# Writing a transformer block's result by row scatters on GpSimd in place of plain stores on SyncE

### What does this kernel compute?

```python
B, T, C = x.shape                    # 8, 512, 128
x = x + layernorm(attention(layernorm(x)))      # 16 heads, masked in chunks of 64
xf = layernorm(x)
weights, idx = gate(xf)              # 16 experts in 4 groups, 2 are chosen
h = silu(xf @ We1 + be1) * (xf @ We3 + be3)     # 64 hidden channels of each expert
y = sum over experts of combine * (h @ We2 + be2)
z = (silu(xf @ ws1 + bs1) * (xf @ ws3 + bs3)) @ ws2 + bs2
x = x + layernorm(y + z)
```

### What was edited?

SyncE no longer stores the result. GpSimd writes it by indirect DMAs, one for each tile of 128 tokens: each of 128 rows of 512 bytes goes to the row of the output whose number stands in `row_of`, which GpSimd fills once by an iota. The tile 0 of a batch is sent after unit 8 of the next batch, the tiles 1 to 3 after units 0 to 2 of the batch behind that. The four tiles of the last batch are sent one after another at the end, and the tiles 1 to 3 of the one before it just ahead of the last inversion of the deviation. The loop of GpSimd over the batches is written out.

```diff
+        row_of = sb("row_of", [P, B * NT], mybir.dt.int32)
...
-            def store_out(b):
-                sp.wait_ge(out_ready, b + 1)
-                sp.dma_start(out_dram[:, batch_of(b, NT), :], out_sb).then_inc(stored, 16)
-
...
             with sp.Fori(0, B // 2 - 2) as i:
-                store_out(i * 2)
                 load_xf(i * 2 + 3, 1)
-                store_out(i * 2 + 1)
                 load_xf(i * 2 + 4, 0)
-            store_out(B - 4)
             load_xf(B - 1, 1)
-            for b in range(B - 3, B):
-                store_out(b)
-            sp.wait_ge(stored, 16 * B + 1)
+            sp.wait_ge(stored, 16 * NT * B)
...
                 dve.wait_ge(y_normed, b + 1)
-                dve.wait_ge(stored, b * 16 + 1)
+                if not (isinstance(b, int) and b == 0):
+                    dve.wait_ge(stored, b * (16 * NT))
                 nc.vector.tensor_tensor(out_sb, y_n, xall[:, batch_of(b, NT), :], ALU.add).then_inc(out_ready, 1)
...
+            def store_tile(b, t):
+
+                pool.wait_ge(out_ready, b + 1)
+                n = b * NT + t
+                nc.gpsimd.indirect_dma_start(out, bass.IndirectOffsetOnAxis(ap=row_of[:, n:n + 1], axis=0),
+                                             out_sb[:, t, :], None).then_inc(stored, 16)
+
             def expert_batch(b):
                 for p in range(NP):
                     hidden_lower(b, p)
-                    if p == 4 and not (isinstance(b, int) and b == 0):
+                    if p == 4 and b > 0:
                         inverse_deviation(3, b - 1)
+                    if p == NP - 1 and b > 0:
+                        store_tile(b - 1, 0)
+                    if p < NT - 1 and b > 1:
+                        store_tile(b - 2, p + 1)
...
-            expert_batch(0)
-            expert_batch(1)
-            with pool.Fori(2, B) as b:
+            nc.gpsimd.iota(row_of[:, :], [[P, B * NT]], channel_multiplier=1).then_inc(rows_numbered, 1)
+            pool.wait_ge(rows_numbered, 1)
+            for b in range(B):
                 expert_batch(b)
+            for t in range(1, NT):
+                store_tile(B - 2, t)
             inverse_deviation(3, B - 1)
+            for t in range(NT):
+                store_tile(B - 1, t)
```

More of the change, by code:

```diff
@@ L267, in block_kernel @@
         wait_carrier = [sem("wait_carrier_dve"), sem("wait_carrier_pool")]
-        out_ready, stored = sem("out_ready"), sem("stored")
+        out_ready, stored, rows_numbered = sem("out_ready"), sem("stored"), sem("rows_numbered")
         def bank_of(number):
@@ L291, in block_kernel @@
         x_dram = x.rearrange("(n p) c -> p n c", p=P)
-        out_dram = out.rearrange("(n p) c -> p n c", p=P)
         @block.sync
@@ L298, in _ @@
             sp.sem_inc(xf_saved, 1)
-            sp.sem_inc(stored, 1)
             sp.dma_start(xall[:, 0:NT, :], x_dram[:, 0:NT, :]).then_inc(x_first, 16)
@@ L1376, in expert_batch @@
                     hidden_lower(b, p)
-                    if p == 4 and not (isinstance(b, int) and b == 0):
+                    if p == 4 and b > 0:
                         inverse_deviation(3, b - 1)
-                    if isinstance(b, int) and (b, p) == (1, 0):
+                    if p == NP - 1 and b > 0:
+                        store_tile(b - 1, 0)
+                    if p < NT - 1 and b > 1:
+                        store_tile(b - 2, p + 1)
+                    if (b, p) == (1, 0):
                         inverse_deviation(1, LAST)
-                    if isinstance(b, int) and (b, p) == (1, 1):
+                    if (b, p) == (1, 1):
                         add_x(LAST)
-                    if isinstance(b, int) and (b, p) == (1, 3):
+                    if (b, p) == (1, 3):
                         inverse_deviation(2, LAST)
-            expert_batch(0)
-            expert_batch(1)
-            with pool.Fori(2, B) as b:
+            nc.gpsimd.iota(row_of[:, :], [[P, B * NT]], channel_multiplier=1).then_inc(rows_numbered, 1)
+            pool.wait_ge(rows_numbered, 1)
+            for b in range(B):
                 expert_batch(b)
+            for t in range(1, NT):
+                store_tile(B - 2, t)
             inverse_deviation(3, B - 1)
+            for t in range(NT):
+                store_tile(B - 1, t)
 _OUT = ((B, T, C), "float32")
```

### What did one profiled run look like?

How to read it: one execution, slowest core, us unless ns; L and a number is a source line. 1 busy time by engine, 2 the same in 40 slices (tenths; PEclk the granted TensorE clock), 3 DMA queues, 4 the chain that set the end, 5 groups by cost and what they waited for, 6 DMA issues and landing times.

```text
span 653.3 us, 12439 instructions
## 1 busy us (share of the span) xinstructions
PE 596.8 (91%) x3688; PEld 389.6 (60%) x3688; DVE 474.3 (73%) x949; ACT 361.6 (55%) x641; POOL 305.6 (47%) x449
## 2 busy tenths in 40 slices
PE   2589999999999999999999999878998879999993
PEld 2355556556556656656656656445876557787772
DVE  3685666886876867877876778894687986767764
ACT  2056666666556656666666666544456345555451
POOL 5713534534633632642642543442474435656553
PEclk9678999999989989999999999969999999999997
DMA  8320210220220210221221223000102011011001
GB/s 270 86 42 15 51 34 16 53 64 15 51 63 5 57 34 32 50 43 36 48 44 36 48 44 102 2 29 4 34 1 81 0 49 49 2 48 48 16 0 33
DMA packets 20717, 28.35 MB, mean 43 GB/s; under 512 B 4272, under 2 KB 9040, under 8 KB 20560
## 3 DMA queue, kind: packets, MB, share of 16 engines
q1 hardware_dynamic: 20688, 28.00, 17.6%
HBM read 9.11 MB, written 6.29 MB: 24 GB/s over the span
## 4 chain that ended last, share of the span: by engine, by line
PE 69%; DVE 13%; POOL 5%; issue 5%; ACT 4%; DMA 1%; SPq 1%; POOLq 0%; ACTq 0%; DVEq 0%
PE ps_b L470 13%; PE ps_o L486 12%; PE ps_a L437 10%; PE ps_a L440 4%; PE ps_a L397 4%; DVE negmax L934 4%; PE ps_a L399 4%; PE ps_a L398 4%; PE ps_m L496 2%; POOL km L1371 2%; DVE after L901 2%; PE ps_o L397 2%; PE ps_o L398 2%; PE ps_o L399 2%; POOL rstd L1251 2%
## 5 line engine op out<-in xcount | busy, mean ns | idle before, releaser
L747 ACT ACTIVATE pt<-ps_b 128x512 f32<-128x512 f32 (+1 forms) x352 | 191.5, 558 | 129.7 <-PE ps_b L470 125.7
L934 DVE TENSOR_REDUCE negmax<-ps_a 128x2 f32<-128x1024 f32 (+2 forms) x192 | 196.9, 1040 | 49.1 <-PE ps_a L440 47.1
L470 PE MATMUL ps_b<-qd,km 104*128 104x256 f32 (+3 forms) x512 | 169.5, 391 | 5.4 <-ACT pt L747 4.3
L1371 POOL TENSOR_TENSOR km<-pt,km 128x512 fp32r<-128x512 f32 x72 | 92.9, 1291 | 91.8 <-ACT km L838 90.8
L470 PEld LDWEIGHTS ps_b<-qd,km 104*128 104x128 f32 x512 | 86.2, 197 | 75.8 <-ACT pt L747 36.9
L437 PE MATMUL ps_a<-km,qd 96*128 96x512 f32 (+1 forms) x352 | 116.2, 405 | 10.6 <-DMA km<-qk_split 7.4
L1274 POOL TENSOR_SCALAR_AFFINE_SELECT pt<-pt 64x512 f32<-64x512 f32 x128 | 88.4, 690 | 76.5 <-ACT pt L747 56.7
L486 PE MATMUL ps_o<-pt,vaug 128*32 128x512 f32 (+3 forms) x1024 | 100.9, 470 | 0.9 <-POOL pt L1279 0.9
L831 ACT ACTIVATE pt<-ps_a,b13c 128x512 f32<-128x512 f32 x72 | 49.4, 688 | 63.1 <-PE ps_a L399 62.2
L1168 DVE SCALAR_TENSOR_TENSOR pt<-ps_a,b13c,pt 128x512 f32<-128x512 f32 x64 | 47.8, 747 | 35.8 <-PE ps_b L615 31.1
L437 PEld LDWEIGHTS ps_a<-km,qd 96*128 96x128 f32 x352 | 64.1, 201 | 15.8 <-issue 7.5
(11 more groups left out here) (151 smaller groups left out, 863.4 us busy)
## 6 DMA issues: line engine op xcount, KB each, us to landing
qd<-qk_split SPq DMA_DIRECT2D x32, 128.0 KB
km<-qk_split SPq DMA_DIRECT2D x128, 32.0 KB
qd<-qk_split SPq DMA_DIRECT2D x32, 64.0 KB
km<-qk_split SPq DMA_DIRECT2D x128, 16.0 KB
xfT_kept<-xfs_hi SPq DMA_DIRECT2D x8, 256.0 KB, 2.1
xfT_kept<-xfs_lo SPq DMA_DIRECT2D x8, 256.0 KB, 2.2
xfT_hi<-xfT_kept SPq DMA_DIRECT2D x8, 256.0 KB, 3.1
xfT_lo<-xfT_kept SPq DMA_DIRECT2D x8, 256.0 KB, 3.3
```

Of the source, the lines that this page charges most:

```text
L470: last = nc.tensor.matmul(bank[:, i * width:i * width + width], km[0:ROWS_SHIFTED, g, j, P * k:P * k + P], qd[0:ROWS_SHIFTED, g, 0:width], ...
L747: nc.scalar.activation(pt[:, k, heads[0]:heads[0] + len(heads), T - width:T], src, ACT.Exp).then_inc(exps_done, 1)
L934: nc.vector.tensor_reduce(negmax[:, g % 2, t, heads[0]:heads[0] + len(heads)], src, AX.X, ALU.max, negate=True).then_inc(maxes_done, 1)
L1371: nc.gpsimd.tensor_tensor(h_lo[p % 3], hbuf[p % 3], h_hi[p % 3].bitcast(F32), ALU.subtract).then_inc(h_split, 1)
```

### What were the times without the change?

| | |
|---|---|
| time, median of two runs | 653.91 us |
| the profiled execution's own time | 655.15 us |
| its span | 653.3 us |
| PE (TensorE) busy | 596.8 us, 91% of the span |
| DVE (VectorE) busy | 474.3 us, 73% |
| ACT (ScalarE) busy | 361.6 us, 55% |
| POOL (GpSimd) busy | 305.6 us, 47% |
| PE in the chain of work that ended last | 69% |
| DMA queue q1, of the hardware kind | 20688 packets, 28.00 MB, 17.6% of 16 engines |

### What did the forecast say?

TensorE was taken to set the expert stage's time, with SyncE's plain stores off the path except the last. Sum: 653.9 + 0.7 (stage) + 0.3 (overrun) + 4.4 (end) = about 659.3 us, range 656 to 672 us.

### Faster or slower?

Slower: a run takes 1.7% more time than it did.

The kernel with the scatters took 663.94 us (median of two runs, 662.01 and 665.88 us) against 653.91 us: a ratio of 1.017, with a 95% interval from 1.0101 to 1.0238. It is slower, by about 10 us in these runs; the interval leaves open whether by more or by less than 2%. Measured again on one chip beside the kernel before, it took 659.79 us against 653.42 us (1.0115, from 1.0054 to 1.0176): slower by 6.4 us, and under 2%.

What follows compares the result with a forecast made beforehand.

Steps and rivals of the forecast that it cites:

- The price of a scatter: On GpSimd, each scatter estimated at 1.2 us, between SyncE's 0.37 us issue and a whole pass of 1.28 to 1.30 us.
- The strongest rival on record: A scatter holds GpSimd 2 us: 2 to 3 us lost in most batches, 10 at the end, about 678 us; slower: 0.19.
- The stage: Expert stage: four scatters, 4.8 us, nearly fit 5.18 us of gaps; about 0.1 us a batch lost, under 1 us in all.
- The overrun ahead of the last deviation: Before the last deviation: four scatters of batch 6, 4.8 us, overrun GpSimd's 4.46 us wait by 0.3 us.
- The end: After the last addition: four scatters in a row, 4.8 us in place of 0.37 us of issue, plus 4.4 us.
- The serial issue: After the last addition, the last four scatters follow one another on GpSimd, 4.8 us.
- The landing itself: At the end of the span: a landing like the old plain store's, about 2.4 us after its issue.

### Why was the prediction right in its direction and size, and where it missed?

The forecast was 659.3 us, within 656 to 672 us, and most likely within 2%. The change took 663.94 us at first, and 659.79 us when it was measured again beside the kernel before (the repetition); both lie in the range. That the repetition comes within 0.5 us of the forecast is in part luck: the forecast added up 5.4 us of loss, and the parts read from the trace, below, add up to 8.7 us. The main cause of the measured loss is the serial issue of the last four scatters by GpSimd: from the last addition to the end 2.73 us became 8.56 us, 5.8 of those 8.7 us. With only the last batch scattered, the kernel took 656.9 us where it took 651.7 us with all stores plain; with one scatter in place of four at the end, that stretch fell from 8.54 to 4.58 us.

- **The price of a scatter.** Taken as 1.2 us, between the 0.37 us of an issue by SyncE and the 1.3 us of a whole pass. Measured: 1.01 us, and 0.17 to 0.30 us ahead of each, so 1.2 to 1.3 us together. Right. The strongest rival on record, a scatter that holds GpSimd for 2 us, did not occur.
- **The stage.** The step that failed: the forecast took the gaps of one settled batch for all, and summed them, so that 4.8 us of scatters nearly fit 5.18 us of gaps, with under 1 us lost in all. With the end put back to one plain store, the stage still lost 2.3 us, and 2.2 us in the repetition. A settled batch lost 0.26 us and not 0.1 us, because a sum of gaps doesn't tell the start of each pass: three passes in a row started late, before the wide gap came. And some 1.9 us were lost in one batch whose passes lie close together. The timeline of POOL in that batch of the kernel before has two such pairs:

```profile
501.85 1.26 POOL L1371 TENSOR_TENSOR km<-pt,km 128x512 fp32r<-128x512 f32 x1 [2.85 <-ACT km L838]
503.52 1.28 POOL L1371 TENSOR_TENSOR km<-pt,km 128x512 fp32r<-128x512 f32 x1 [0.41 <-ACT km L838]
...
531.24 1.28 POOL L1371 TENSOR_TENSOR km<-pt,km 128x512 fp32r<-128x512 f32 x1 [3.73 <-ACT km L838]
532.85 1.30 POOL L1371 TENSOR_TENSOR km<-pt,km 128x512 fp32r<-128x512 f32 x1 [0.33 <-ACT km L838]
```

  The same two pairs in the kernel after, with a scatter inside:

```profile
498.76 1.26 POOL L1362 TENSOR_TENSOR km<-pt,km 128x512 fp32r<-128x512 f32 x1 [1.45 <-ACT km L828]
500.18 1.01 POOL L1369 DMA_INDIRECT out<-pt,row_of  x1 [0.15 <-issue]
501.22 1.30 POOL L1362 TENSOR_TENSOR km<-pt,km 128x512 fp32r<-128x512 f32 x1
...
529.07 1.28 POOL L1362 TENSOR_TENSOR km<-pt,km 128x512 fp32r<-128x512 f32 x1 [3.73 <-ACT km L828]
530.51 1.07 POOL L1369 DMA_INDIRECT out<-pt,row_of  x1 [0.17 <-issue]
531.62 1.29 POOL L1362 TENSOR_TENSOR km<-pt,km 128x512 fp32r<-128x512 f32 x1
```

  From pass to pass 1.67 us became 2.46 us, and 1.61 us became 2.55 us, together 1.7 of the 1.9 us. The clock isn't the cause: between the two pairs it fell in the repetition (0.50 from 518 to 520 us), but the passes there, the fourth to the ninth of the batch, took 21.33 us, against 21.31 us before. With every tile sent one unit later, so that only the first of the two pairs had a scatter inside it, that batch lost 1.2 us in place of 1.9 us. The idle time of 2 to 4 us ahead of the first pass of each pair is no use to a scatter that is sent behind it.
- **The overrun ahead of the last deviation.** Forecast at 0.3 us. In the profiled execution after the change the last of those four scatters ends at 648.12 us and the mean and variance are ready at 647.92 us, so 0.2 us; TensorE's granted clock was 0.50 from 644 to 646 us, and the mean and variance were ready 6.1 us after the last pass began, where it took 5.2 us in the repetition. In the repetition, where the clock stayed at 1.00 until TensorE was done, at 644 us, they were ready at 644.96 us and the last scatter ended at 646.04 us, so 1.1 us. From the last pass to the end of the last addition it took 9.80 us in the repetition, 9.13 us in the kernel before, where the clock was 0.66 from 644 to 646 us, and 8.78 us in the two kernels with the loop written out and plain stores in the stage. Right in kind; the size was forecast too small, and a clock that falls hides it.
- **The end.** Forecast at 4.4 us, measured at 5.8 us. The serial issue was right: the four scatters take 4.84 us from the first's start to the last's end, for 4.8 us. Two terms were left out. GpSimd begins 0.79 us after the addition, where SyncE began 0.03 us after it. And from the last issue's end to the end of the span 2.93 us pass, where it was 2.33 us. The landing itself was as forecast, 2.3 us from a scatter's start where a plain store took 2.4 us; but SyncE's closing wait for TensorE's queue, behind the landing, took 1.4 us in place of 0.2 us.

The sum of the parts by the trace of the repetition against that of the kernel before is 2.2 us in the stage, 0.7 us between its last pass and the addition, and 5.8 us at the end, 8.7 us in all. The measured differences of 10.0 and 6.4 us lie on both sides of it. The start of the expert stage, ahead of which stands nothing of the change but an iota of 0.16 us, moves by some microseconds from one execution to the next: the first hidden-state pass began between 446.73 and 453.77 us in the eight traces. What moves it is shown only in part: 1.2 of the 3.1 us between the first two traces came from the clock of one block of 32 matmuls (3.55 us before, 2.36 us after).

The Trainium skill (DMA: Bandwidth & Descriptors, Anatomy of one DMA — SWDGE (gpsimd) path) calls the descriptor generation a small, variable part, and the fixed cost one of completion. The measured hold of the engine is not small: a scatter of 128 rows holds GpSimd for 1.01 us of the 2.3 us to its landing, and four in a row end 1.26 us apart. How much of the 1.01 us is descriptor generation no run here shows. The same page (Issuing engine by pattern) gives simple stores to SyncE; the trace agrees, 0.37 us of issue on SyncE for 256 KB against 4.84 us for four scatters on GpSimd.

### What carries over to other kernels?

In this kernel a store cut into scatters took GpSimd's time once for each piece, 1.2 to 1.3 us for 128 rows. Inside a loop, set it against the idle gap ahead of each following instruction, one by one and in every batch, not against their sum. After the last computation there is no gap at all, so the number of pieces counts in full there: leave the last result to one plain store by an engine that is free. Not tried were four plain stores by SyncE in place of one, and a plain store by GpSimd. So whether the price lies in the scattered rows, or in any store that GpSimd issues, is open.

### What did the runs show of the hardware that was not expected?

- GpSimd began a scatter 0.79 us after the addition that it waited for (0.95 us where it was the kernel's first scatter), SyncE a plain store 0.03 us after it.
- Back to back, scatters stand 1.26 us apart, though each lasts 0.95 to 0.96 us: 0.30 us between them is spent on issuing.
- After the last landing SyncE's wait for TensorE's queue was 1.2 to 1.4 us in the four kernels that scatter both in the stage and at the end (1.2 us in the one with a single scatter at the end), and 0.2 us in the kernel before and in those that scatter nowhere, only in the stage, or only the last batch. Why is open: it was not tried.
- TensorE's granted clock was down between 530 and 535 us in some executions and not in others, with scatters and without: it was 0.66 in the kernel after, 0.71 with all stores plain and 1.00 in the kernel before. It lengthened the expert stage by about 1.2 us, as much as half of what the scatters do there. In the third batch of the stage, between about 498 and 532 us, it fell for 4 to 8 us in all five kernels that scatter in the stage, and in none of the three others; why is open. That fall cost next to nothing: in the change measured again the clock was 0.50 from 518 to 520 us and 0.70 from 520 to 522 us, and the fourth to the ninth pass of that batch took 21.33 us, against 21.31 us in the kernel before at a clock of 1.00.
